# Who restacks the keys and queries, and when the weights of a two-layer attention kernel are loaded, projected and multiplied

## The edit

- The restacking of groups 2 and 3 goes from SP's list to POOL's, each group with its own semaphores; POOL issues the nine DMAs of a group at once.
- SP issues the flies behind the stack of group 0's keys, and W_exp, W_con and two small loads behind the stacks of group 1. Half of group 0's queries are stacked by ScalarE's queue. The 1 MB of w2 is loaded in two halves at blocks 10 and 11 instead of whole at block 2. POOL fetches the first experts' weights later.
- POOL fills the second half of `qs` later, splits two quarters of w1 before its work on `xr` and the down matrices and two between the stacks, and crosses the up matrix last. VectorE fills the second half of `ks` behind the first statistics.
- The projections of the filling are in another order (second-layer keys and values of group 2 behind the first queries).
- `turn_up`, `down_first` and `down_second`, with their copies by ScalarE, go from the first mixture to the last three blocks of the loop.

```diff
+        def stack_k(eng, g, groups):
+            for i in groups:
+                eng.dma_start(ks[32 * i:32 * i + HD, g % 2, :, :],
+                              kt_row[32 * i:32 * i + 32, g, :]
+                              ).then_inc(s[f"ks_ld{g}"], 16)
...
         # SP
-            sp.dma_start(flies, a["flies"]).then_inc(s["ld_fly"], 16)
             sp.wait_ge(s["ks_fill"], 1)
             sp.wait_ge(s["kt_rdy"], 1)
-            stack_k(0)
-            sp.dma_start(wdn[:, :, :], a["L1_ffn_W_con"]).then_inc(s["ld_ffn"], 16)
-            sp.dma_start(mats[:, W_T, :].rearrange("p (c d) -> p c d", c=HC), a["L1_ffn_W_exp"]).then_inc(s["ld_ffn"], 16)
+            stack_k(sp, 0, range(HG))
+            sp.dma_start(flies, a["flies"]).then_inc(s["ld_fly"], 16)
+            sp.wait_ge(s["qs_zero"], 1)
+            sp.wait_ge(s["qt_rdy"], 1)
+            stack_q(sp, 0, range(HG // 2))
+            sp.wait_ge(s["ks_fill"], 2)
+            sp.wait_ge(s["kt_rdy"], 2)
+            stack_k(sp, 1, range(HG))
+            sp.dma_start(mats[:, W_T, :]..., a["L1_ffn_W_exp"]).then_inc(s["ld_exp"], 16)
...
+            stack_q(sp, 1, range(HG))
+            sp.dma_start(wdn[:, :, :], a["L1_ffn_W_con"]).then_inc(s["ld_con"], 16)
...
             for b in range(NB):
                 stack_max(b)
-                g = b // GB + 1
-                if b == 2:
+                if b in (10, 11):
                     sp.wait_ge(s["xr_rdy"], G)
-                    sp.dma_start(w2_sb[:, :, :], a["L0_ffn_w2"]).then_inc(s["ld_w2"], 16)
-                if b % GB == 0 and 2 <= g < G:
-                    sp.wait_ge(s["kt_rdy"], g + 1)
-                    sp.wait_ge(s["st_mm"], (g - 1) * GB * HG)
-                    stack_k(g)
-                if b % GB == 1 and 2 <= g < G:
-                    sp.wait_ge(s["qt_rdy"], g + 1)
-                    stack_q(g)
+                    part = slice((b - 10) * E // 2, (b - 9) * E // 2)
+                    sp.dma_start(w2_sb[:, part, :], a["L0_ffn_w2"][:, part, :]).then_inc(s["ld_w2"], 16)
...
         # POOL
-            pool.memset(qs[:, :, :, :], 0.0).then_inc(s["qs_zero"], 1)
+            pool.memset(qs[:, 0, :, :], 0.0).then_inc(s["qs_zero"], 1)
...
+            split(0)
+            split(1)
...          # xr, bcd, the down matrices, across(wdn)
+            def stack(g):
+                pool.wait_ge(s["ks_fill"], 2)
+                pool.wait_ge(s["kt_rdy"], g + 1)
+                pool.wait_ge(s["qt_rdy"], g + 1)
+                pool.wait_ge(s["st_mm"], (g - 1) * GB * HG)
+                stack_k(pool, g, range(HG))
+                stack_q(pool, g, range(HG))
+                pool.dma_start(qs[HD:P:32, g % 2, :, :], qs[HD + 1:P:32, g % 2, :, :]
+                               ).then_inc(s[f"qs_ld{g}"], 16)
+
+            stack(2)
+            split(2)
+            split(3)
+            stack(3)
+
+            pool.wait_ge(s["up_ev2"], 1)
+            own.then_wait(across(mats[:, W_T, :], ubw2[:, 0, :, :], 1))
...
         # ACT
+            stack_q(act, 0, range(HG // 2, HG))
...
                 if b == NB - 1:
                     router_exp(0)
+                    taken("up_turned", wup, SB[2][:, :], "wup_rdy")
                 if b == NB:
                     gates_t(0)
+                    taken("dn_mm2", wdn_flat, SB[1][:, :], "wd_rdy")
...
                     high_t(0)
+                    taken("dn_mm1", mats[:, HALFWAY, :], SB[1][:, :], "dn_ev1")
...
         # PE
             turn_rows0(0)
-            keys(2)
+            keys0(2)
             pe.wait_ge(s["ld_wb"], 16)
             queries(0)
+            keys1(2)
+            both_values(2)
             turn_rows0(1)
-            both_values(2)
             queries(1)
...
                 if b == NB - 2:
                     turn_normed(0)
+                    down_first()
+                if b == NB - 1:
+                    turn_up()
...
+            down_second()
             turn_gates(0)
...
+            pe.wait_ge(s["wup_rdy"], 1)
+            pe.wait_ge(s["wd_rdy"], 1)
             pe.wait_ge(s["w1_split"], E // 4)
-            pe.wait_ge(s["ld_w2"], 16)
+            pe.wait_ge(s["ld_w2"], 16 * 2)
...
-                    if e == 4 and first(g):
-                        turn_up()
-                    if e == 7 and first(g):
-                        down_first()
-                    if e == 11 and first(g):
-                        down_second()
...
         # DVE
-            own.then_wait(dve.tensor_copy(ks[:, 0, :, :], which[:, HD:HD + 1].unsqueeze(2).to_broadcast([P, HR, GB * M])))
-            dve.tensor_copy(ks[:, 1, :, :], ks[:, 0, :, :]).then_inc(s["ks_fill"], 1)
+            keys_of = which[:, HD:HD + 1].unsqueeze(2).to_broadcast([P, HR, GB * M])
+            dve.tensor_copy(ks[:, 0, :, :], keys_of).then_inc(s["ks_fill"], 1)
...
             variances(GB, stats[:, 0:GB, :], mean[:, 0:GB])
+            dve.tensor_copy(ks[:, 1, :, :], keys_of).then_inc(s["ks_fill"], 1)
```

More of the change, by code:

```diff
@@ L197, in turned_bank @@
             return bank[3 + (HG * b + gg) % 3]
-        names = """ld_x0 ld_x1 ld_x2 ld_x3 ld_wa ld_wb ld_kb ld_small ld_w2 ld_moe ld_ffn ld_fly ctx_ld0 ctx_ld1 ctx_ld2 ctx_ld3 id_rdy consts qs_zero ks_fill
+        names = """ld_x0 ld_x1 ld_x2 ld_x3 ld_wa ld_wb ld_kb ld_small ld_w2 ld_moe ld_exp ld_con ld_fly ctx_ld0 ctx_ld1 ctx_ld2 ctx_ld3 id_rdy consts qs_zero ks_fill
             tanh_rdy xr_rdy xn_rdy xn_turned bvb_rdy bo_mm v1_rdy xnt_rdy
-            k0_mm kt_rdy k1_mm k1_rdy v_mm v_rdy q_mm qt_rdy ks_ld0 ks_ld1 qs_ld0 qs_ld1
+            k0_mm kt_rdy k1_mm k1_rdy v_mm v_rdy q_mm qt_rdy ks_ld0 ks_ld1 qs_ld0 qs_ld1 ks_ld2 ks_ld3 qs_ld2 qs_ld3
             s_mm nt_rdy nt_turned mxr_rdy mx_ld0 mx_ld1 bo_rdy st_mm exp_rdy v_st pv_mm ot_rdy ot_turned on_rdy on_turned ont_rdy o_mm x1_rdy
@@ L235, in low, with stack_q @@
             return xhl[:, :, :].rearrange("p s c -> p (s c)")[:, bass.ds((g % 2) * 2 * GT + GT, GT)]
+        def stack_k(eng, g, groups):
[3 more added lines that the diff above has]
+                              ).then_inc(s[f"ks_ld{g}"], 16)
+        def stack_q(eng, g, groups):
+            for i in groups:
+                eng.dma_start(qs[32 * i:32 * i + HD, g % 2, :, :],
+                              q_rows[g][32 * i:32 * i + 32, :]
+                              ).then_inc(s[f"qs_ld{g}"], 16)
         block = ctx.enter_context(nc.Block())
@@ L254, in _ @@
                          ).then_inc(s["ld_small"], 16)
-            sp.dma_start(flies, a["flies"]).then_inc(s["ld_fly"], 16)
[L257 to L270, removed]
             sp.wait_ge(s["ks_fill"], 1)
             sp.wait_ge(s["kt_rdy"], 1)
-            stack_k(0)
-            sp.dma_start(wdn[:, :, :], a["L1_ffn_W_con"]).then_inc(s["ld_ffn"], 16)
-            sp.dma_start(mats[:, W_T, :].rearrange("p (c d) -> p c d", c=HC), a["L1_ffn_W_exp"]).then_inc(s["ld_ffn"], 16)
+            stack_k(sp, 0, range(HG))
[6 more added lines that the diff above has]
+            stack_k(sp, 1, range(HG))
+            sp.dma_start(mats[:, W_T, :].rearrange("p (c d) -> p c d", c=HC), a["L1_ffn_W_exp"]).then_inc(s["ld_exp"], 16)
+            sp.wait_ge(s["qs_zero"], 2)
+            sp.wait_ge(s["qt_rdy"], 2)
+            stack_q(sp, 1, range(HG))
+            sp.dma_start(wdn[:, :, :], a["L1_ffn_W_con"]).then_inc(s["ld_con"], 16)
             sp.dma_start(wg_sb[:, :], a["L0_ffn_wg"]).then_inc(s["ld_moe"], 16)
             sp.dma_start(b2_sb[:, :], a["L0_ffn_b2"]).then_inc(s["ld_moe"], 16)
[L279 to L285, removed]
             def stack_max(b):
@@ L328, in _ @@
                                base=0, pattern=[[-1, P]], channel_multiplier=1).then_inc(s["id_rdy"], 1)
-            own.mark(pool.memset(vst[:, :, :, :], 0.0))
-            pool.memset(qs[:, :, :, :], 0.0).then_inc(s["qs_zero"], 1)
[L331 to L335, removed]
+            pool.memset(qs[:, 0, :, :], 0.0).then_inc(s["qs_zero"], 1)
             NQ = E // 4
@@ L383, in _ @@
             inverse_root(2, NB - GB, False)
-            fetch(0)
-            fetch(1)
+            pool.memset(qs[:, 1, :, :], 0.0).then_inc(s["qs_zero"], 1)
+            own.then_wait(pool.memset(vst[:, :, :, :], 0.0))
+            pairs = vst[:, :, :, :].rearrange("p b (x i) c -> p b x i c", i=2)
+            own.then_wait(pool.memset(pairs[:, :, :, 0, HD:HD + 1], 1.0))
+            pool.memset(pairs[:, :, :, 1, 16 + HD:16 + HD + 1], 1.0).then_inc(s["consts"], 1)
+            pool.wait_ge(s["consts"], 1)
             pool.tensor_scalar(b1c[:, :], b1_in[:, 1, :], 1.0, None, ALU.add).then_inc(s["b1_rdy"], 1)
@@ L429, in _ @@
             pool.wait_ge(s["ld_fly"], 16)
+            fetch(0)
+            fetch(1)
             L2, H2 = 2 * NLOW * LOW, 2 * NHIGH * HIGH
@@ L433, in _, with split @@
             pool.wait_ge(s["up_mats"], 1)
[L434 to L439, removed]
-            pool.wait_ge(s["bo_rdy"], 1)
-            for g in range(G):
-                rows_ = slice(g * GB, (g + 1) * GB)
```

(73 more changed lines are left out.)

## What the kernel has to compute

```python
x = x + tanh(g_xattn[0]) * attention16(layernorm(x), ctx)      # 16 heads of 8, Wq Wk Wv Wo with biases
x = x + tanh(g_ffn[0])   * moe(layernorm(x))                   # rms norm, 16 experts, the best 4, w1 128x256, w2 128x128
x = x + tanh(g_xattn[1]) * attention1(layernorm(x), ctx)       # one head of 128
x = x + tanh(g_ffn[1])   * ffn(layernorm(x))                   # W_exp to 512, 9 butterfly stages, gelu, 9 stages, W_con
```

## The kernel as it stood

| | us |
|---|---|
| median of 3 | 359.78 (358.71 to 362.36) |
| the profiled execution, its own time | 361.01 |
| its span | 359.0 |
| TensorE busy in the span | 324.3 |

### Its profile

How to read it: one execution, slowest core, us unless ns; L and a number is a source line. 1 busy time by engine, 2 the same in 40 slices (tenths; PEclk the granted TensorE clock), 3 DMA queues, 4 the chain that set the end, 5 groups by cost and what they waited for, 6 DMA issues and landing times.

```text
span 359.0 us, 7310 instructions
## 1 busy us (share of the span) xinstructions
PE 324.3 (90%) x2654; PEld 230.4 (64%) x2654; DVE 241.2 (67%) x603; ACT 212.2 (59%) x411; POOL 150.0 (42%) x235
## 2 busy tenths in 40 slices
PE   4977898788888998999999978999979999899986
PEld 2555687577677876666676556666646666647766
DVE  8641356636676363869889896878958888768251
ACT  3643256536566745695676766668676566764733
POOL 6488999891061030215944550037200285311020
PEclk9988899969999957999999999999999999999999
DMA  7974003610300003423432322323224332000100
GB/s 222 241 175 54 3 3 123 161 23 4 66 3 6 5 5 117 133 81 106 125 108 69 98 78 94 117 58 106 95 76 115 95 105 99 18 1 2 59 29 32
DMA packets 14771, 27.93 MB, mean 78 GB/s; under 512 B 2104, under 2 KB 3784, under 8 KB 14600
## 3 DMA queue, kind: packets, MB, share of 16 engines
q1 hardware_dynamic: 13312, 24.22, 23.8%
q0 software_dynamic: 576, 2.10, 2.0%
q10 hardware_dynamic: 848, 1.15, 1.0%
HBM read 24.05 MB, written 1.18 MB: 70 GB/s over the span
## 4 chain that ended last, share of the span: by engine, by line
PE 66%; DVE 14%; ACT 7%; issue 6%; DMA 4%; SPq 1%; ACTq 0%; POOL 0%; DVEq 0%; POOLq 0%
PE bank L1078 11%; PE bank L913 7%; PE bank L1067 6%; PE bank L1069 6%; PE bank L1068 6%; PE bank L939 5%; PE bank L1212 4%; PE bank L1197 3%; PE bank L920 2%; DMA rings<-qt_row 2%; DVE nt L1332 2%; DVE rings L1518 2%; DMA rings<-mxr 1%; DVE ks L1264 1%; DVE rings L1521 1%
## 5 line engine op out<-in xcount | busy, mean ns | idle before, releaser
L1067 PE MATMUL bank<-xhl,w_hi 128*128 128x512 f32 x128 | 75.7, 591 | 0.7 <-ACT rings L772 0.7
L772 ACT ACTIVATE rings<-bank,cols 128x512 f32<-128x512 f32 x64 | 44.1, 689 | 49.6 <-PE bank L1069 49.3
L1332 DVE TENSOR_REDUCE nt<-bank 128x4 f32<-128x480 f32 x64 | 39.9, 650 | 41.0 <-PE bank L920 41.0
L1518 DVE SCALAR_TENSOR_TENSOR rings<-rings,gates 128x512 f32<-128x512 f32 x64 | 47.6, 744 | 19.0 <-ACT rings L772 18.7
L1069 PE MATMUL bank<-xhl,w_hi 128*128 128x512 f32 x128 | 50.9, 398 | 0.0
L1068 PE MATMUL bank<-xhl,w_lo 128*128 128x512 f32 x128 | 50.8, 397 | 0.0
L913 PE MATMUL bank<-rings,ks 32*120 32x128 f32 x512 | 39.2, 293 | 6.4 <-DVE nt L1332 3.6
L776 ACT ACTIVATE rings<-bank,b1c 128x512 f32<-128x512 f32 x64 | 44.0, 688 | 0.6
L920 PE MATMUL bank<-ks,rings 32*128 32x120 f32 x512 | 39.0, 292 | 3.3 <-DMA rings<-qt_row 2.0
L913 PEld LDWEIGHTS bank<-rings,ks 32*120 32x120 f32 x512 | 32.9, 189 | 12.1 <-issue 6.3
L1067 PEld LDWEIGHTS bank<-xhl,w_hi 128*128 128x128 f32 x128 | 24.6, 192 | 18.2 <-issue 8.1
(11 more groups left out here) (243 smaller groups left out, 621.7 us busy)
## 6 DMA issues: line engine op xcount, KB each, us to landing
gates<-gate_rows SPq DMA_DIRECT2D x64, 256.0 KB, 3.1
bw<-in_L_ffn_w POOLq DMA_DIRECT2D x4, 512.0 KB, 5.2
x_sb<-in_x SPq DMA_DIRECT2D x4, 256.0 KB, 7.7
x_sb<-in_L_ffn_w SPq DMA_DIRECT2D x1, 1024.0 KB, 6.3
wide<-in_ctx ACTq DMA_DIRECT2D x4, 240.0 KB, 7.3
ks<-kt_row SPq DMA_DIRECT2D x16, 60.0 KB
out<-xr SPq DMA_DIRECT2D x3, 256.0 KB, 2.1
gates<-in_flies SPq DMA_DIRECT2D x1, 704.0 KB, 12.5
```

The source lines that it names most:

```text
L772: act.activation(esg[:, e % 2, :], SB[1 + e % 2][:, :], ACT.Gelu_apprx_sigmoid, bias=b1_in[:, 0, e:e + 1]).then_inc(s["m_sg"], 1)
L1067: pe.matmul(bk[:, :], w1_hi[:, e, branch, :], low(g), start=True, stop=False)
L1332: dve.tensor_reduce(nt[:, b % 2, OF[n], :], score_bank(b, n)[:, 0:HR * M].rearrange("p (r m) -> p r m", r=HR), AX.X, ALU.max, negate=True) ...
L1518: dve.scalar_tensor_tensor(eq[:, j, :], esg[:, j, :], GELU_LIMIT, gates[:, (n - 1) % NG, :], ALU.min, ALU.mult).then_inc(s["m_eq"], 1)
```

## A guess before measuring

TensorE works most of each 4.9 us attention block, so only its standstills or lower-clock time can be won. 359.8 - 2.3 - 4.7 - 0.5 = 352.3, plus 0.7 gives 353.0 us; range 348.0 to 359.0.

## Timing with the edit

The kernel now needs 0.59% less time.

| | before | after |
|---|---|---|
| median | 358.36 us (20 runs) | 356.60 us (20 runs) |
| lowest to highest | 355.83 to 363.44 | 354.22 to 360.55 |
| the profiled execution, its own time | 361.01 | 356.27 |
| its span | 359.0 | 354.5 |

The ratio is 0.9941, with a 95% interval of 0.9915 to 0.9968: the change makes the kernel 0.6% faster, about 2 us, where 1.9% were forecast. 356.6 us lies inside the stated range.

The account below looks back on a forecast made before the run.

Parts of the forecast that it names:

- 0.7 us added for a wait: Attention loop, restacks by POOL: 0.7 us put on top of the 352.3 us sum for part of a wait on POOL.
- The step that failed: POOL's list ahead of group 2's stack: POOL free at about 62 us, stack there within the 9.8 us allowed.
- the way to the other side: Restacks: POOL's issues take twice as long, both stacks 4 us late, clock falls, products lengthen loop's end: 364 us; slower 0.10.
- Restacking of group 2: Attention loop: maxima's transfer of 5.13 us beside w2 stalls TensorE and lowers its clock; 4.7 us lost, all to go.
- The start: Filling: TensorE's 2.0 us wait for group 0's queries goes, plus 0.3 us for the fill leaving VectorE's first pass.
- The weight products: Last layer's products leave a TensorE-bound mixture (2.2 us) for a loop end at the lower clock: about even.
- 2.3 + 4.7 + 0.5 - 0.7: Gains at the start (2.3 us), group 2's restack (4.7) and group 3's restack (0.5), less 0.7 for waiting on POOL.

## Looking back

### Why the prediction was wrong

**The main cause of the small gain: POOL came too late with the stack.** The forecast let POOL be free at about 62 us and called that tight, with 0.7 us added for a wait. In the changed kernel POOL issued the stack of group 2 at 67.84 us, 8.3 us after TensorE had freed the slot, and TensorE then waited 6.4 us. Around the two stacks the changed kernel loses 10.2 us against undisturbed blocks, 6.8 at group 2 and 3.4 at group 3; the kernel before lost 5.4. With the restacking alone given back to SP the loss is 1.4 to 1.5 us and the kernel takes 351.75 us, 0.982 of the time before (0.978 to 0.987). With POOL's own stacks kept and its list reordered, so that the stack of group 2 is issued as soon as the slot is free, it takes 353.3 us (0.988 of the time before, 0.981 to 0.995); it loses 0.5 us at group 2 and 1.1 at group 3. So the loss at group 2 came neither from POOL as the issuer nor from its nine DMAs, but from what stood ahead of them. The 3.4 us at group 3 are another matter: there POOL was on time. A block's maxima took 4.6 us beside its copies, TensorE waited 1.6 us and ran on at a clock of 0.74 and 0.83. With the list reordered the same transfer and a wait of 1.7 us cost 1.1 us, with the clock at 1.00; why it held there is not shown.

**The step that failed** is the sentence "POOL had done what now stands ahead of it, but for two splits, at 51.2 us; with the splits (7 us) and a later start it is free at about 62". From 51.2 us it became 67.6. The two splits took 8.8 us with the issues of their loads, not 7. The later start, taken as about 4 us, was 7.6: POOL began on the butterfly matrices at 27.39 instead of 19.84 us. Its timeline there, in the changed kernel:

```profile
18.63 1.80 POOL L370 MEMSET rings<- 128x2048 f32 x1
...
25.29 0.24 POOL L415 COPY ones_low<-sums 128x64 f32<-128x64 f32 x1 [3.23 <-DVE sums L1334]
```

What stands ahead of these lines ran 1.1 us later than before, as POOL waited longer for VectorE. Then came the fills that the change had moved there (3.1 us, the first line), and a wait of 3.2 us for VectorE's block sums, which the change had moved behind the norm of all groups. From the first issue to the last landing the stack then took 8.2 us (forecast 7.7: the nine issues 5.0 instead of 5.2, the last landing 3.8 from its issue where 2.5 were counted, a figure for which no row was given) of the 9.8 us that were there. So 6.4 of the 8.3 us of delay became TensorE's: it stood for that time and then ran at 0.50 of its clock from 76 to 80 us. The forecast had named late stacks as the way to the other side, with twice the issue time as their reason; the issues took 0.54 to 0.65 us each, 0.55 in the median, about as estimated.

**Restacking of group 2: most of the 4.7 us were there to be won, but not by the reason given.** The forecast blamed the 1 MB of w2 for the transfer of 5.13 us. That was a misreading: in the trace w2, issued at 53.56 us, had landed over 7 us before the maxima were sent at 67.30. With w2 alone moved to blocks 10 and 11 in the kernel before, the transfer took 5.29 us and the kernel 1.006 of its time. A load of 512 KB of expert weights, issued 0.9 us ahead of the maxima, was in flight with them. In the change the two loads of that time are issued at 40.3 and 44.7 us, and with SP as the issuer, its four issues still ahead of the maxima, the transfer takes 3.9 us and group 2's stack costs 0.9 us in all. The Trainium skill, in "DMA: Bandwidth & Descriptors", Queues, rings and completion order, says that each DMA engine takes turns between the queues that have work for it, packet by packet; 8 KB that land in 5.1 and 5.3 us beside such loads and in 3.9 us without them agree with that. That the loads are the reason was read from the traces; no run moved them alone.

**The start: more than forecast, and uncertain.** Forecast 2.3 us; the trace has 4.8 (first turned scores at 41.35 instead of 46.15). Only a part of it is the new order: in the trace before, the clock is 0.83 from 28 to 42 us, after it is 1.00, and eight products of the values take 3.5 us there mostly at the lower level and 1.9 at the full one. The six traces with the new filling begin their turned scores between 41.4 and 45.9 us, 43.1 in the mean, the latest two with the clock at 0.87; the two with the old filling at 46.2 and 46.7. By these the gain is some 3.3 us, but it varies by more than that from trace to trace. That is one reason why the two traces are 4.5 us apart while the medians are 1.8 apart.

**The weight products: forecast "about even", worth 1.1%.** With them back in the first mixture the kernel took 1.0053 of the time before, against 0.9941. The mixture gave back the 2.2 us that the forecast had counted. They cost nothing at the loop's end: TensorE was idle there in part (busy 2.8 of 4 us without them), and with them its clock stayed at 1.00 where it falls to 0.59 and 0.56 without. With other products of the same size in their place, and the real ones in the mixture, the clock held too and the span was 1.2 us shorter, though by their ratios (1.0053 and 1.0022) the intervals of the two kernels overlap. So the term put at nothing was worth some 4 us, nearly as much as the largest gain of the forecast.

In sum the forecast counted 2.3 + 4.7 + 0.5 - 0.7 = 6.8 us. The traces have 4.8 + 1.6 + 3.0 from the filling, the loop's end and the mixture, and -4.9 from the two stacks that were to bring 4.5. That the measured time still lies in the stated range is in part luck: the stacks missed by 9.4 us in one direction, the start and the products by 7.1 in the other. The base of the forecast, 359.8 us, was the median of three executions; that of twenty is 358.4.

### What to carry to other kernels

Before a chore is moved to an engine that is off the critical path, add up that engine's own list from its first wait on, with every wait that the change moves in it; an engine busy for 45% of the span can still be 8 us late for one deadline. If the sum is tight, put what has a deadline ahead of what has none. And products that fill TensorE's idle time just before a stretch bound by it can cost less than their length, or nothing as here, where its clock stayed up too.

### What the runs showed of the hardware

- TensorE's clock fell without a long stop. With the weight products in the mixture the longest wait at the loop's end was 1.2 us, and the clock was at 0.59 and 0.56 for the eight microseconds from 132 us on; in the kernel before it was at 0.75 from 124 to 128 us although TensorE had no wait longer than 0.4 us from 116 us on. At the loop's end it stayed at 1.00 in all five traces with products there and fell in all three without.
- Waits of 5.7 to 6.4 us and of 2.6 to 2.8 us were followed by a clock of 0.50. Waits of 1.0 to 1.7 us went either way: 1.1 to 1.4 us with SP restacking and 1.7 us with POOL's list reordered left it at 1.00, 1.6 us in the changed kernel were followed by 0.74 and 0.83.
- A plain DMA of 60 or 64 KB inside SBUF takes POOL 0.55 us to issue and SP 0.67 us, in the median.
